# Expert tiles as pairs of 64-row halves in two column parts of TensorE

### Which function is being tuned?

```python
logits = flat @ router_w.T + router_bias            # 2048 x 32
topk_scores, topk_idx = top_k(softmax(logits), 4)   # then normalised over the 4
h = silu(einsum('nd,ehd->neh', flat, gate_w)) * einsum('nd,ehd->neh', flat, up_w)
expert_out = einsum('neh,edh->ned', h, down_w)
sel = take_along_axis(expert_out, topk_idx[:, :, None], axis=1)
out = (sel * topk_scores[:, :, None]).sum(axis=1)
out = out + silu(flat @ sgate_w.T) * (flat @ sup_w.T) @ sdown_w.T   # shared expert
```

### Which lines change?

A pair of half tiles of 64 rows, each with an expert of its own, takes the place of a tile: an expert's rows are padded to 64 in place of 128, which gives 80 pairs. The rows become the stationary operand, the upper half in TensorE's columns 0 to 63 and the lower in 64 to 127, and 256 columns of gate and up weights are streamed. So the product has rows on partitions, and the hidden values are turned by a new transpose and a copy on ScalarE before the down product. The upper half's weights are streamed from `weights` at a register's offset; ScalarE copies all 768 columns of the lower half's expert to one of four `second` buffers. The scaled eviction moves from ScalarE to VectorE, four steps behind. Row loads are two of 64 rows each. TensorE's order is: turn hidden of j + 1, down of j, row transposes of j + 4, gate and up of j + 3.

```diff
 UNROLL = 4
-SLOT_TILES = -(-((N * TOPK + E * (P - 1)) // P) // UNROLL) * UNROLL
+HALF = P // 2
+SLOT_TILES = -(-((N * TOPK + E * (HALF - 1)) // P) // UNROLL) * UNROLL
+HALVES = 2 * SLOT_TILES
...
-DEPTH = 2
+GATE_LEAD, TURN_LEAD = 3, 4
+DEPTH = UNROLL
...
-                sp.dma_start(xg[:, r, :], slot_rows[bass.ds(first, P), :]).then_inc(ld_xg[r], 16)
+                sp.dma_start(xg[0:HALF, r, :], slot_rows[bass.ds(first, HALF), :]).then_inc(ld_xg[r], 16)
+                sp.dma_start(xg[HALF:P, r, :], slot_rows[bass.ds(second, HALF), :]).then_inc(ld_xg[r], 16)
...
-            def gate_and_up(k, r):
+            def gate_and_up(k, r, w):
 
                 q = r % 2
+                pe.wait_ge(x_rdy, k + 1)
                 pe.wait_ge(w_rdy, k + 1)
-                pe.wait_ge(x_rdy, k + 1)
-                for a in range(2):
-                    for i in range(C):
-                        mm = pe.matmul(m_bank[q][:, a * P:(a + 1) * P], gate_up[q][:, 2 * i + a, :], xT[q][:, i, :],
-                                       start=i == 0, stop=i == C - 1)
+                for i in range(C):
+                    pe.matmul(m_bank[q][0:HALF, 0:2 * EH], xT[q][:, i, 0:HALF], weights[:, bass.ds(w + 2 * EH * i, 2 * EH)],
+                              start=i == 0, stop=i == C - 1)
+                    mm = pe.matmul(m_bank[q][HALF:P, 0:2 * EH], xT[q][:, i, HALF:P], second[r][:, 2 * EH * i:2 * EH * (i + 1)],
+                                   start=i == 0, stop=i == C - 1)
                 mm.then_inc(g_full, 1)
 
-            def project_down(k, r, w):
+            def turn_hidden(k, r):
 
                 q = r % 2
                 pe.wait_ge(h_rdy, k + 1)
+                pe.transpose(o_bank[q][:, 0:P], hidden[q], ident[:, :]).then_inc(t_full, 1)
+
+            def project_down(k, r, w):
+
+                q = r % 2
+                pe.wait_ge(t_rdy, k + 1)
                 if not isinstance(k, int) or k >= 2:
                     pe.wait_ge(yo_rdy, k - 1)
-                pe.matmul(y_bank[q][:, 0:D], hidden[q], weights[:, bass.ds(w + C * D, D)],
-                          start=True, stop=True).then_inc(y_full, 1)
+                pe.matmul(y_bank[q][0:HALF, 0:D], hidT[q][:, 0:HALF], weights[:, bass.ds(w + C * D, D)], start=True, stop=True)
+                pe.matmul(y_bank[q][HALF:P, 0:D], hidT[q][:, HALF:P], second[r][:, C * D:], start=True, stop=True)                    .then_inc(y_full, 1)
...
             def body(first):
 
+                ahead = [load_offset(first + r) for r in range(GATE_LEAD)]
                 for r in range(BODY):
-                    w, = load_offsets(first + r, 1)
-                    tile(first + r, r, w)
+                    j = first + r
+                    if not isinstance(j, int) or j + 1 < SLOT_TILES:
+                        turn_hidden(j + 1, (r + 1) % UNROLL)
+                    project_down(j, r % UNROLL, ahead.pop(0))
+                    if not isinstance(j, int) or j + TURN_LEAD < SLOT_TILES:
+                        turn_rows(j + TURN_LEAD, (r + TURN_LEAD) % UNROLL)
+                    if not isinstance(j, int) or j + GATE_LEAD < SLOT_TILES:
+                        ahead.append(load_offset(j + GATE_LEAD))
+                        gate_and_up(j + GATE_LEAD, (r + GATE_LEAD) % UNROLL, ahead[-1])
...
-            def place_gate_up(r, w):
-
-                act.copy(gate_up[r % 2], weights[:, bass.ds(w, 2 * C * EH)].rearrange("p (c n) -> p c n", c=2 * C))\
-                    .then_inc(w_rdy, 1)
+            def place_second(k, r):
+
+                if not isinstance(k, int) or k >= UNROLL:
+                    act.wait_ge(y_full, k - UNROLL + 1)
+                w, = load_numbers(act, offs[0:1, bass.ds(k + SLOT_TILES, 1)], (E - 1) * WORDS, OFFSETS_BOUNDED)
+                act.copy(second[r], weights[:, bass.ds(w, WORDS)]).then_inc(w_rdy, 1)
...
-                    act.activation(yo[:, o, :], [s_bank[2], misc][r % 2][:, 0:D], ACT.Copy,
-                                   scale=chosen[:, bass.ds(k - DEPTH, 1), 0]).then_inc(yo_rdy, 1)
-                if w is not None:
-                    place_gate_up(r + 1, w)
+                if not fixed or 2 <= k <= SLOT_TILES + 1:
+                    act.wait_ge(t_full, k - 1)
+                    act.copy(hidT[r % 2], o_bank[r % 2][:, 0:P]).then_inc(t_rdy, 1)
+                if not fixed or k + 1 < SLOT_TILES:
+                    place_second(k + 1, (r + 1) % UNROLL)
...
+                    dve.tensor_scalar(yo[:, r, :], [s_bank[2], misc][r % 2][:, 0:D], chosen[:, bass.ds(k - DEPTH, 1), 0], None,
+                                      ALU.mult).then_inc(yo_rdy, 1)
```

More of the change, by code:

```diff
@@ L249, in build @@
         gate, hidden = ring[0:2], ring[2:4]
-        gate_up = [chunks(g, 2 * C) for g in gated]
+        hidT = [g[:, 0:P] for g in gated]
+        second = [xn2T[:, i // 2, i % 2 * WORDS:(i % 2 + 1) * WORDS] for i in range(UNROLL)]
         zpair = [z.rearrange("p (t j d) -> p t j d", t=2, j=TOPK) for z in cut(weights, [2 * TOPK * D] * PAIRS)]
@@ L285, in build @@
         iota_p = sb("iota_p", [P, 1])
+        iota_h = sb("iota_h", [P, 2])
         iota_j = sb("iota_j", [P, NT * TOPK], I32)
@@ L297, in build @@
         fill_i = sb("fill_i", [1, E], I32)
[L298 to L302, removed]
+        tile_cmp = sb("tile_cmp", [P, 2, E])
+        tile_e = sb("tile_e", [P, 2])
+        tile_0 = sb("tile_0", [P, 2])
+        tile_r = sb("tile_r", [P, 2])
+        tile_ok = sb("tile_ok", [P, 2])
         tile_rb = sb("tile_rb", [P, P])
-        tile_row_i = sb("tile_row_i", [1, SLOT_TILES], I32)
-        tile_eb = sb("tile_eb", [P, 1], BF16)
-        offs = sb("offs", [1, SLOT_TILES], I32)
+        tile_row_i = sb("tile_row_i", [1, HALVES], I32)
+        tile_eb = sb("tile_eb", [P, 2], BF16)
+        offs = sb("offs", [1, HALVES], I32)
         slot_f = sb("slot_f", [P, NT * TOPK])
@@ L385, in build @@
         w_rdy = sem("w_rdy")
+        t_full = sem("t_full")
+        t_rdy = sem("t_rdy")
         g_full = sem("g_full")
@@ L450, in fill_last_tiles @@
                 for first in load_numbers(eng, fill_i[0:1, e:e + FILL_LOADS], NO_TOKENS - P, "an expert has at most N tokens"):
-                    eng.dma_start(slot_rows[bass.ds(first, P), :], zeros[:, :]).then_inc(filled, 16)
+                    eng.dma_start(slot_rows[bass.ds(first, HALF), :], zeros[0:HALF, :]).then_inc(filled, 16)
         def wait_summed(eng, t):
@@ L571, in _, with half_rows_from, load_rows @@
             sp.wait_ge(scattered, 16 * NT * TOPK)
-            def tile_rows_from(k):
-                return load_numbers(sp, tile_row_i[0:1, bass.ds(k, UNROLL)], NO_TOKENS, "a tile starts within its expert's rows")
-            def load_rows(k, r, first):
+            def half_rows_from(k, h):
+                return load_numbers(sp, tile_row_i[0:1, bass.ds(k + h * SLOT_TILES, UNROLL)], NO_TOKENS,
+                                    "a tile starts within its expert's rows")
+            def load_rows(k, r, first, second):
                 if not isinstance(k, int):
@@ L581, in load_rows @@
                     sp.wait_ge(meta_2, k - UNROLL + 1)
-                sp.dma_start(xg[:, r, :], slot_rows[bass.ds(first, P), :]).then_inc(ld_xg[r], 16)
-            for k, first in enumerate(tile_rows_from(0)):
-                load_rows(k, k, first)
+                sp.dma_start(xg[0:HALF, r, :], slot_rows[bass.ds(first, HALF), :]).then_inc(ld_xg[r], 16)
+                sp.dma_start(xg[HALF:P, r, :], slot_rows[bass.ds(second, HALF), :]).then_inc(ld_xg[r], 16)
+            upper, lower = half_rows_from(0, 0), half_rows_from(0, 1)
+            for k in range(UNROLL):
+                load_rows(k, k, upper[k], lower[k])
             with sp.Fori(1, SLOT_TILES // UNROLL) as i:
-                for r, first in enumerate(tile_rows_from(i * UNROLL)):
-                    load_rows(i * UNROLL + r, r, first)
+                upper, lower = half_rows_from(i * UNROLL, 0), half_rows_from(i * UNROLL, 1)
+                for r in range(UNROLL):
+                    load_rows(i * UNROLL + r, r, upper[r], lower[r])
             for i in range(UNROLL):
@@ L729, in beside @@
                     n = slice(0, SLOT_TILES)
-                    pe.matmul(small[0:1, 256:256 + SLOT_TILES], tile_eb[n, 0:1], identb[n, n], start=True, stop=True)
-                    pe.matmul(small[:, 384:384 + SLOT_TILES], tile_rb[n, :], ident[n, n], start=True, stop=True)\
+                    for h in range(2):
+                        pe.matmul(small[0:1, 256 + h * SLOT_TILES:256 + (h + 1) * SLOT_TILES], tile_eb[n, h:h + 1], identb[n, n],
+                                  start=True, stop=True)
+                    pe.matmul(small[0:1, 160:160 + SLOT_TILES], tile_rb[n, HALF:HALF + 1], ident[n, n], start=True, stop=True)
+                    pe.matmul(small[:, 416:416 + SLOT_TILES], tile_rb[n, :], ident[n, n], start=True, stop=True)\
                         .then_inc(tile_rows, 1)
@@ L778, in _, with load_offset @@
```

(78 more changed lines are left out.)

10 lines of the change are left out of this document (1 added, 9 removed).

### What did one profiled run look like?

How to read it: one execution, slowest core, us unless ns; L and a number is a source line. 1 busy time by engine, 2 the same in 40 slices (tenths; PEclk the granted TensorE clock), 3 DMA queues, 4 the chain that set the end, 5 groups by cost and what they waited for, 6 DMA issues and landing times. The chain is left out here.

```text
span 585.8 us, 11246 instructions
## 1 busy us (share of the span) xinstructions
PE 518.8 (89%) x2811; PEld 300.8 (51%) x2812; DVE 384.4 (66%) x1222; ACT 310.6 (53%) x642; POOL 291.6 (50%) x379
## 2 busy tenths in 40 slices
PE   3287998989998899979989898989999999999955
PEld 1132223333442333423423565549999999999633
DVE  4376787668869778798855148236666666666286
ACT  2221766666665565645576122027777777777100
POOL 5821650252712554404170057716777777777291
PEclk9776999999999899979999999999999999999979
DMA  6656282037401177101012994954555556554692
GB/s 195 196 177 204 72 195 53 29 117 163 91 2 56 64 226 183 59 1 64 33 38 70 433 394 164 309 173 149 171 174 174 167 170 180 168 176 137 251 407 96
DMA packets 60105, 90.57 MB, mean 155 GB/s; under 512 B 8263, under 2 KB 50855, under 8 KB 59559
## 3 DMA queue, kind: packets, MB, share of 16 engines
q1 hardware_dynamic: 47862, 64.72, 36.4%
q0 software_dynamic: 7680, 21.37, 10.2%
q10 hardware_dynamic: 4528, 4.07, 2.1%
HBM read 55.56 MB, written 34.28 MB: 153 GB/s over the span
## 5 line engine op out<-in xcount | busy, mean ns | idle before, releaser
L1294 DVE TENSOR_REDUCE mx<-m_bank 128x1 f32<-128x512 f32 x256 | 163.6, 681 | 59.2 <-PE m_bank L691 58.3
L907 ACT ACTIVATE weights<-s_bank 128x512 f32<-128x512 f32 x256 | 141.3, 604 | 97.8 <-PE s_bank L679 97.1
L691 PE MATMUL m_bank<-weights 96*128 96x512 bf16 x256 | 103.2, 408 | 27.3 <-DVE mx L1294 16.2
L1120 POOL DMA_INDIRECT choice_rows<-late,dest_k x96 | 94.4, 983 | 33.7 <-POOL dest_k L1112 23.2
L679 PE MATMUL s_bank<-weights 99*128 99x512 bf16 x256 | 98.5, 392 | 6.4 <-DMA weights<-mturn 4.7
L798 PE MATMUL m_bank<-late,early 128*128 128x128 f32 x768 | 102.4, 277 | 0.4 <-ACT early L938 0.4
L798 PEld LDWEIGHTS m_bank<-late,early 128*128 128x128 f32 x768 | 94.4, 193 | 0.6 <-ACT early L938 0.6
L1081 POOL DMA_INDIRECT slot_rows<-xrow,slot_i x64 | 62.6, 978 | 46.6 <-DVEq L1285 27.0
L705 PE MATMUL o_bank<-weights 128*32 128x512 f32 x512 | 70.6, 624 | 0.0
L691 PEld LDWEIGHTS m_bank<-weights 96*128 96x128 bf16 x256 | 29.3, 115 | 77.2 <-DVE mx L1294 49.4
L679 PEld LDWEIGHTS s_bank<-weights 99*128 99x128 bf16 x256 | 25.9, 102 | 66.3 <-ACT weights L907 30.7
(11 more groups left out here) (172 smaller groups left out, 770.6 us busy)
## 6 DMA issues: line engine op xcount, KB each, us to landing
late<-slot_rows SPq DMA_DIRECT2D x96, 134.0 KB
weights<-in_wall SPq DMA_DIRECT2D x4, 3072.0 KB, 19.7
weights<-parts SPq DMA_DIRECT2D x36, 256.0 KB, 5.2
weights<-choice_rows SPq DMA_DIRECT2D x16, 512.0 KB, 11.6
parts<-early SPq DMA_DIRECT2D x16, 384.0 KB, 2.5
slot_rows<-zeros SPq DMA_DIRECT2D x33, 134.0 KB, 3.0
weights<-parts SPq DMA_DIRECT2D x18, 128.0 KB, 2.6
early<-in_ctxT SPq DMA_DIRECT2D x4, 512.0 KB, 5.2
```

The source lines that it names most:

```text
L691: pe.matmul(m_bank[n % M_BANKS][:, :], qs[b % 2][0:SHIFT_ROW, h, t:T:QT], ks[b % 2][0:SHIFT_ROW, h, :], start=True, stop=True).then_inc(m_ ...
L907: act.activation(expo[s % P_RING], s_bank[s % S_BANKS][:, :], ACT.Exp, scale=SCALE).then_inc(exp_done, 1)
L1120: pool.indirect_dma_start(choice_rows, bass.IndirectOffsetOnAxis(ap=dest_k[r][:, 0:1], axis=0), yo[:, r, :], None).then_inc(z_out[r], 16)
L1294: dve.tensor_reduce(mx[:, g % 2, t * GH + j:t * GH + j + 1], m_bank[n % M_BANKS][:, :], AX.X, ALU.max, negate=True).then_inc(m_done, 1)
```

### How long did it take before?

| quantity | before |
|---|---|
| median time | 587.44 us |
| profiled execution's own time, and its span | 587.72 us, 585.8 us |
| mean granted clock of TensorE | 0.955 |
| busy over the span: TensorE, VectorE, ScalarE, GpSimd | 518.8, 384.4, 310.6, 291.6 us |
| busy in 440 to 480 us: TensorE, VectorE, ScalarE, GpSimd | 40.00, 25.43, 31.49, 29.69 us |
| granted clock and DMA share in 440 to 480 us | 1.00, 0.57 |
| start of the first row transposes of the loop | 390.65 us |

### Did it help?

The edit cost 6.7% of the run time.

The kernel after takes 626.39 us (median of 4 runs, 622.95 to 627.39) against 588.05 us before on the same chip: a ratio of 1.0674, 95% interval 1.0629 to 1.0719. It is 38 us slower where 12 us were forecast as gain. The profiled execution has a span of 625.6 us, 39.8 more than before.

The account below looks back on a forecast made before the run. TensorE was taken to bound the expert loop: a step of 0.11 + 0.43 + 0.22 + 0.90 = 1.66 us, about 1.74 with layout changes, times 80 is 139 us against 149. The 10 us gain was taken as 12: 575 us, between 562 and 595.

Parts of the forecast that it names:

- the expert loop is bound by TensorE: Expert loop: TensorE sets the pace, busy 40.00 of 40 us between 440 and 480 us, at a granted clock of 1.00.
- 64-row parts run side by side: Products in column parts: the halves overlap, so gate and up take 0.90 us, not 1.80, and down 0.43.
- The price of the changes: Expert loop step: 0.05 to 0.15 us more for changes between whole array and parts, making 1.66 us about 1.74.
- The strongest way to the other side: TensorE's step becomes 1.98 us, 158 us in all, kernel near 597 us; chance of slower by over 1%: 0.17.
- more and dearer instructions on TensorE's queue: One way to the 1.98 us step: 15 weight loads and matmuls in place of 12, five register addresses in place of one.
- parts that overlap badly: Other way to the 1.98 us step: two column parts on TensorE overlap badly; kernel near 597 us.
- Two smaller terms: TensorE's step: gate and up 0.90 us side by side; five addresses from registers in place of one.
- ScalarE and VectorE leave room for 1.7 us: Expert loop step: ScalarE 1.39 us, VectorE about 0.4 beside its old 0.98; both below 1.7 us, ScalarE close with waits.

### Why was the prediction wrong?

- **Main cause.** The kernel became 38 us slower (588.05 to 626.39 us) because a step of the expert loop takes 2.22 us in place of 1.55, and 80 x 2.22 = 178 us is more than 96 x 1.55 = 149. Of the 2.22 us, 0.60 are lost at four points a step where TensorE passes between its whole array and two column parts, about 0.15 us each. It is shown from both sides: with only the down product of the kernel before split in two column parts (two such changes a tile, the lower part with another expert's weights), that kernel was 30 us slower and its tile 1.85 us in place of 1.55; with two of the four taken out of the kernel after by order alone it came down to 610.24 us (4.0% above the kernel before in place of 6.7%); with none, by doing the transposes in parts too, to 611.38 us, although TensorE had more to do.
- **That the expert loop is bound by TensorE** was right, before and after: busy 40.00 and 39.25 of 40 us in the middle of the loop.
- **That 64-row parts run side by side** was right. Both halves of a product start within 0.01 us, and their streaming time is that of one.
- **The price of the changes** was the step that failed. The forecast gave 0.05 to 0.15 us a step for changes between whole array and parts, though it had just read 0.15 us lost at a single product in parts in attention, and then took even less, for a gain of 12 us. It took the price once a step. A step has four changes, and each pays: 0.60 us against about 0.08, or 0.5 x 80 = 42 us. The strongest way to the other side that it named, a step of 1.98 us and 597 us, was too small and had other causes: more and dearer instructions on TensorE's queue, or parts that overlap badly. With nine more pairs of weight load and product a step the kernel became faster, and the parts overlap to 0.01 us. Two smaller terms were off as well: gate and up stream in 0.86 us and not 0.90, which made the forecast 0.04 us a step too long, and the kernel has three products a step with a register's address, where the forecast counted five. The Trainium skill, TensorEngine Tiling (Array Packing), section Tiling Modes, says that changing the tiling mode drains the engine, while changing only between tiles of a mode does not. The traces agree: 0.15 us at each change, and in the variant all in parts, where only the tile changes, stretches of 0.22 and 0.43 us with nothing lost.
- **That ScalarE and VectorE leave room for 1.7 us** was not borne out as a statement on the step. With all work of the loop on the whole array and no change of layout (the lower half's own expert left out), the mean step was still 1.87 us, against 1.62 to 1.66 of streaming. Part of that is TensorE's own: at the first instruction of each loop body of 8 steps it stood idle, in that variant for 0.63 to 0.92 us eight times, though the values it was to turn had been ready for over 1.3 us. In the kernel after the same stop costs 0.3 us in seven of nine places, 2 us in all. The steps between the stops still took 1.82 us on average. Cutting ScalarE's copy from 768 to 128 columns left the mean at 1.87, so the length of that copy was no limit; a hold by VectorE's scaled eviction is seen in the trace, but was not tried. What makes the stop is open. It is what a faster TensorE would meet next, at about 80 x 1.87 = 149 us, the time of the old loop.
- **The opening** was left out of the forecast. From the first row transpose to the first down product the new loop takes 10.9 us in place of 4.0. It runs three rounds of transpose, wait for the copy, gate and up, of 3.2 us each, at a granted clock of 0.50 until beyond 404 us; the old one had the full clock from 396. With the next rows turned before each gate and up, this stretch took 8.2 us and the clock rose before 400.
- **The rest**: the loop starts 3.7 us later and the part behind it is 1.8 us longer. At its start TensorE waits 5.42 us for the load of the first rows in place of 2.20; what delays that load was not traced. The variants of the new kernel start their loop between 391.2 and 396.1 us, and the old kernel with its down product in parts at 393.1, so a good part of it may differ from run to run.

The sum: 27.4 us in the steps, 6.9 in the opening, 3.7 before it and 1.8 behind it, together 39.8, the difference of the two profiled spans.

### What carries over to other kernels?

Before small products are packed into parts of TensorE, count how often a step changes between whole array and parts, and charge each change (0.15 us here) against the tiles saved: 16 tiles of 96 saved 25 us of 149, four changes a step cost 48, and 0.07 us more of streaming a step cost 6. Put all instructions of one layout together, or do the transposes in parts as well; each of the two took the kernel from 626 to about 611 us, and both kernels stay slower than the one before. A loss read at one product in a trace has to be multiplied by the places where it will occur. Where a row names the engine that ended a wait, look whether the value waited for had long been there: here it had, and the stops stood at the start of each loop body.

### What did the runs show of the hardware?

- A change between whole array and two column parts costs about 0.15 us at full clock, in both directions: four changes 0.60 us a step, two changes 0.30 us a tile; with two changes a step the transposes took 0.48 us in place of 0.33 and the products in parts 1.45 in place of 1.29. The first weights behind a change are loaded as their matmul starts, with 0.12 to 0.39 us of idle load path before, where the old loop has the transposes' weights loaded 0.2 us ahead (load at 462.49 us, matmul at 462.70).
- Two halves of 64 columns, each with its own stationary and streamed operand in float32, start within 0.01 us of each other and take the time of one product: 0.43 us for 256 columns.
- A float32 transpose done as an ordinary product with the identity in two parts took 0.22 us for 128 columns against 0.11 for the transpose on the whole array.
- TensorE stood idle at the first instruction of each loop body of 8 steps: 0.16 to 0.35 us in the kernel after, in seven of nine places, and 0.63 to 0.92 us in eight of nine places in the variant on the whole array, with the operand ready over 1.3 us before.
- The granted clock was 1.00 from 388 to 392 us and 0.56 from 392 to 396, around a stretch of 5.42 us in which TensorE stood idle. It was at 0.50 (the 1.2 GHz level) from 396 to 404 us, while TensorE was busy 3.40 of each 4 us with gaps of 0.60 us. In the variant with fewer gaps it rose before 400 us.
